# Quantised values of a feed-forward layer read as 16-bit integers out of their rounded words

## The edit

A rounded word holds MAGIC plus the whole number, and the low 16 bits of the word are that number as a signed integer. `codes` is a view of these halves: 16-bit integers, every second one. The pass that subtracts MAGIC and multiplies by the scale falls away for gate, up and the gated values; the scales go into the sigmoid's own scale and into the scalars of the next quantisation (`spread_product`). Of gate's roundings ScalarE now makes rows 1, 3 and 5. Up's roundings move behind the gating: row 0 right after it, rows 1 to 5 in turn with the roundings of the gated values. o is quantised by tiles of 128 tokens, two tiles ahead.

```diff
+        def codes(t):
+            return t.bitcast(I16).rearrange("p (n two) -> p n two", two=2)[:, :, 0]
...
# TensorE, down projection
                 for tb in range(QB):
-                    pe.wait_ge(sem("o_quantised"), tb + 1)
                     for k in range(TB):
+                        pe.wait_ge(sem("o_quantised"), tb * TB + k + 1)
...
# ScalarE
-                def whole(t, q):
-                    step(nc.scalar.activation(t, t, ACT.Identity, scale=qscale[:, q, 1:2], bias=magic[:, 0:1]))
-                    step(nc.scalar.activation(t, t, ACT.Identity, bias=magic[:, 1:2]))
+                def whole(t, q):
+                    return nc.scalar.activation(t, t, ACT.Identity, scale=qscale[:, q, 1:2], bias=magic[:, 0:1])
                 for r in range(RC):
-                    act.wait_ge(sem("gate_quantised"), r + 1)
+                    if r % 2:
+                        step(whole(gate[:, r, :], 2))
+                    else:
+                        act.wait_ge(sem("gate_quantised"), r // 2 + 1)
                     if r >= 2:
                         act.wait_ge(sem("gated"), r - 1)
-                    nc.scalar.activation(sig[r % 2], gate[:, r, :], ACT.Sigmoid).then_inc(sem("sigmoid_done"), 1)
+                    nc.scalar.activation(sig[r % 2], codes(gate[:, r, :]), ACT.Sigmoid, scale=qscale[:, 2, 0:1]).then_inc(sem("sigmoid_done"), 1)
                     act.wait_ge(sem("sigmoid_done"), r + 1)
                     nc.scalar.activation(sig[r % 2], sig[r % 2], ACT.Identity, scale=U16, bias=magic[:, 0:1]).then_inc(sem("sigmoid_rounded"), 1)
-                    whole(up[:, r, :], 1)
                     values1(3 * r, min(3 * r + 3, KT))
-                act.sem_inc(sem("up_quantised"), 1)
+                whole(up[:, 0, :], 1).then_inc(sem("up_quantised"), 1)
                 act.wait_ge(sem("gated_scaled"), 1)
-                for r in range(2, RC):
-                    whole(gate[:, r, :], 3)
-                    nc.scalar.activation(gate[:, r, :], gate[:, r, :], ACT.Copy, scale=qscale[:, 3, 0:1]).then_inc(sem("gated_quantised"), 1)
+                for r in range(1, RC):
+                    whole(gate[:, r, :], 3).then_inc(sem("gated_quantised"), 1)
+                    whole(up[:, r, :], 1).then_inc(sem("up_quantised"), 1)
...
# VectorE
+            def spread_product(tag, first, second, q):
+                step(v.tensor_reduce(amax1[:, 1:2], amax[:, 0, 0:RC], AX.X, ALU.max))
+                v.tensor_scalar(amax1[:, 0:1], amax1[:, 1:2], first, second, ALU.mult, ALU.mult).then_inc(sem("amax_made"), 1)
+                spread_max(tag, 1, q)
+                step(v.tensor_scalar(qscale[:, q, 1:2], qscale[:, q, 1:2], first, second, ALU.mult, ALU.mult))
...
-                def quantise_gate(r):
-                    step(whole(gate[:, r, :], gate[:, r, :], 2))
-                    back(gate[:, r, :], gate[:, r, :], 2).then_inc(sem("gate_quantised"), 1)
-                quantise_gate(0)
+                whole(gate[:, 0, :], gate[:, 0, :], 2).then_inc(sem("gate_quantised"), 1)
                 for r in range(RC):
-                    if r + 1 < RC:
-                        quantise_gate(r + 1)
+                    if r % 2 and r + 1 < RC:
+                        whole(gate[:, r + 1, :], gate[:, r + 1, :], 2).then_inc(sem("gate_quantised"), 1)
                     dve.wait_ge(sem("sigmoid_rounded"), r + 1)
                     step(v.tensor_scalar(sig[r % 2], sig[r % 2], MAGIC, U16 - 1, ALU.subtract, ALU.min))
-                    v.scalar_tensor_tensor(gate[:, r, :], sig[r % 2], 1.0 / U16, gate[:, r, :], ALU.mult, ALU.mult).then_inc(sem("gated"), 1)
+                    v.tensor_tensor(gate[:, r, :], codes(gate[:, r, :]), sig[r % 2], ALU.mult).then_inc(sem("gated"), 1)
...
-                spread_max("g", 1, 3)
+                spread_product("g", qscale[:, 2, 0:1], 1.0 / U16, 3)
                 dve.sem_inc(sem("gated_scaled"), 1)
-                for r in range(2):
-                    step(whole(gate[:, r, :], gate[:, r, :], 3))
-                    step(back(gate[:, r, :], gate[:, r, :], 3))
+                step(whole(gate[:, 0, :], gate[:, 0, :], 3))
                 for r in range(RC):
...
-                    step(v.scalar_tensor_tensor(gate[:, r, :], up[:, r, :], qscale[:, 1, 0:1], gate[:, r, :], ALU.mult, ALU.mult))
+                    step(v.tensor_tensor(gate[:, r, :], codes(gate[:, r, :]), codes(up[:, r, :]), ALU.mult))
...
-                def quantise_o(tb):
-                    o = gate[:, :, QW * tb:QW * tb + QW]
+                def quantise_o(t):
+                    o = gate[:, :, P * t:P * t + P]
                     step(whole(o, o, 4))
                     back(o, o, 4).then_inc(sem("o_quantised"), 1)
                 quantise_o(0)
-                for tb in range(QB):
-                    if tb + 1 < QB:
-                        quantise_o(tb + 1)
-                    for k in range(TB):
-                        t = tb * TB + k
-                        dve.wait_ge(sem("ffn0_down"), t + 1)
-                        v.tensor_tensor(x_res[:, t, :], x_res[:, t, :], ps[:, k % 4, 0:D], ALU.add).then_inc(sem("ffn0_done"), 1)
+                quantise_o(1)
+                for t in range(T):
+                    if t + 2 < T:
+                        quantise_o(t + 2)
+                    dve.wait_ge(sem("ffn0_down"), t + 1)
+                    v.tensor_tensor(x_res[:, t, :], x_res[:, t, :], ps[:, t % 4, 0:D], ALU.add).then_inc(sem("ffn0_done"), 1)
```

More of the change, by code:

```diff
@@ L14 @@
 I32 = mybir.dt.int32
+I16 = mybir.dt.int16
 ALU = mybir.AluOpType
@@ L1406, in back @@
                 return v.tensor_scalar(dst, src, MAGIC, qscale[:, q, 0:1], ALU.subtract, ALU.mult)
-            def row(t, r):
-                return t[:, ds(r, 1), :].rearrange("p a n -> p (a n)")
+            def spread_product(tag, first, second, q):
[3 more added lines that the diff above has]
+                step(v.tensor_scalar(qscale[:, q, 1:2], qscale[:, q, 1:2], first, second, ALU.mult, ALU.mult))
             x_pair = region(ARENA - 2 * D, 2 * D).rearrange("p (k d) -> p k d", k=2)
@@ L1458, in ffn0 @@
                     dve.wait_ge(sem("sigmoid_rounded"), r + 1)
                     step(v.tensor_scalar(sig[r % 2], sig[r % 2], MAGIC, U16 - 1, ALU.subtract, ALU.min))
-                    dve.wait_ge(sem("gate_quantised"), r + 1)
-                    v.scalar_tensor_tensor(gate[:, r, :], sig[r % 2], 1.0 / U16, gate[:, r, :], ALU.mult, ALU.mult).then_inc(sem("gated"), 1)
+                    v.tensor_tensor(gate[:, r, :], codes(gate[:, r, :]), sig[r % 2], ALU.mult).then_inc(sem("gated"), 1)
                     dve.wait_ge(sem("gated"), r + 1)
-                    v.tensor_reduce(amax[:, 0, r:r + 1], gate[:, r, :], AX.X, ALU.max, apply_absolute_value=True).then_inc(sem("gated_max"), 1)
@@ L1464, in ffn0 @@
-                dve.wait_ge(sem("gated_max"), RC)
-                v.tensor_reduce(amax1[:, 0:1], amax[:, 0, 0:RC], AX.X, ALU.max).then_inc(sem("amax_made"), 1)
-                spread_max("g", 1, 3)
+                    v.tensor_reduce(amax[:, 0, r:r + 1], gate[:, r, :], AX.X, ALU.max, apply_absolute_value=True).then_inc(sem("hidden_max"), 1)
+                dve.wait_ge(sem("hidden_max"), 2 * RC * QB + RC)
+                spread_product("g", qscale[:, 2, 0:1], 1.0 / U16, 3)
                 dve.sem_inc(sem("gated_scaled"), 1)
-                for r in range(2):
-                    step(whole(gate[:, r, :], gate[:, r, :], 3))
-                    step(back(gate[:, r, :], gate[:, r, :], 3))
+                step(whole(gate[:, 0, :], gate[:, 0, :], 3))
@@ L1471, in ffn0 @@
                 for r in range(RC):
[L1472 to L1475, removed]
-                    step(v.scalar_tensor_tensor(gate[:, r, :], up[:, r, :], qscale[:, 1, 0:1], gate[:, r, :], ALU.mult, ALU.mult))
+                    dve.wait_ge(sem("up_quantised"), r + 1)
+                    if r:
+                        dve.wait_ge(sem("gated_quantised"), r)
@@ L1477, in ffn0 @@
+                    step(v.tensor_tensor(gate[:, r, :], codes(gate[:, r, :]), codes(up[:, r, :]), ALU.mult))
                     v.tensor_reduce(amax[:, 0, r:r + 1], gate[:, r, :], AX.X, ALU.max, apply_absolute_value=True).then_inc(sem("o_max"), 1)
                 dve.wait_ge(sem("o_max"), RC)
-                v.tensor_reduce(amax1[:, 0:1], amax[:, 0, 0:RC], AX.X, ALU.max).then_inc(sem("amax_made"), 1)
-                spread_max("o", 1, 4)
-                def quantise_o(tb):
-                    o = gate[:, :, QW * tb:QW * tb + QW]
+                spread_product("o", qscale[:, 1, 0:1], qscale[:, 3, 0:1], 4)
```

## The computation

```python
def act_qdq(x):
    qmax = 2.0 ** (ACT_BITS - 1) - 1.0          # ACT_BITS = 16
    scale = jnp.maximum(jnp.max(jnp.abs(x)) / qmax, 1e-12)
    return jnp.clip(jnp.round(x / scale), -qmax - 1.0, qmax) * scale

def fixed_qdq_u16(x):
    scale = 1.0 / 65536.0
    return jnp.clip(jnp.round(x / scale), 0.0, 65535.0) * scale
...
x = act_qdq(x)
up = act_qdq(x @ lpbq_dequant(w_up).T)
gate = act_qdq(x @ lpbq_dequant(w_gate).T)
sig = fixed_qdq_u16(jax.nn.sigmoid(gate))
gate = act_qdq(gate * sig)
o = act_qdq(gate * up)
return o @ lpbq_dequant(w_down).T
```

## The kernel as it stood

| | us |
|---|---|
| median of 3 runs | 1609.74 (1606.87 to 1939.47) |
| profiled execution: time | 1607.49 |
| profiled execution: span | 1605.9 |
| TensorE busy (share of the span) | 1299.7 (81%) |
| ScalarE busy | 1022.5 (64%) |
| VectorE busy | 648.0 (40%) |

### One profiled run, no edit

The page is one execution under the profiler, slowest core; times in us unless marked ns, Lnnn a source line. Parts: engine busy times, 40 slices in busy tenths (PEclk is TensorE's granted clock), DMA queues, the critical chain, the costliest instruction groups (busy, mean ns, idle before and its releaser), DMA issues.

```text
span 1605.9 us, 29557 instructions
## 1 busy us (share of the span) xinstructions
PE 1299.7 (81%) x12278; PEld 588.0 (37%) x12279; DVE 648.0 (40%) x935; ACT 1022.5 (64%) x1255; POOL 128.9 (8%) x156
## 2 busy tenths in 40 slices
PE   7859999999996996309759999999993419999960
PEld 4323333333333443208423333333331305666640
DVE  4454554354445456794542123223226502222213
ACT  4549999999993335860369999999991102222210
POOL 1130000000000000000230000000000160000026
PEclk9979999999997997659879999999996559999995
DMA  7572231221110001003180000100005221111114
GB/s 270 210 263 75 87 95 53 83 73 53 53 42 1 1 0 43 0 14 118 45 296 31 30 15 2 42 2 2 2 2 234 101 95 37 46 46 46 46 46 137
DMA packets 46307, 113.89 MB, mean 71 GB/s; under 512 B 4761, under 2 KB 24857, under 8 KB 44986
## 3 DMA queue, kind: packets, MB, share of 16 engines
q1 hardware_dynamic: 39528, 92.48, 16.7%
q0 software_dynamic: 6368, 18.94, 3.6%
q10 hardware_dynamic: 290, 0.70, 0.1%
HBM read 70.68 MB, written 41.74 MB: 70 GB/s over the span
## 4 chain that ended last, share of the span: by engine, by line
PE 75%; DVE 8%; ACT 7%; POOL 4%; issue 3%; DMA 3%; DVEq 0%; POOLq 0%; SPq 0%; ACTq 0%
PE ps L680 23%; PE ps L693 21%; PE ps L839 9%; PE ps L788 5%; PE ps L856 4%; PE ps L806 3%; ACT streams L1034 2%; POOL xs L515 2%; POOL arena L530 2%; PE ps L707 2%; PE ps L566 2%; PE ps L609 1%; DMA arena<-stack_q 1%; PE ps L635 1%; PE ps L848 1%
## 5 line engine op out<-in xcount | busy, mean ns | idle before, releaser
L1034 ACT ACTIVATE streams<-ps 128x1024 f32<-128x1024 f32 x832 | 765.5, 1267 | 8.8 <-PE ps L680 8.2
L680 PE MATMUL ps<-arena 99*32 99x512 bf16 x6656 | 465.7, 383 | 13.8 <-DMA arena<-stack_q 13.7
L693 PE MATMUL ps<-streams,arena 128*32 128x512 f32 x3328 | 431.1, 593 | 1.0 <-ACT streams L1034 1.0
L680 PEld LDWEIGHTS ps<-arena 99*32 99x32 bf16 x6656 | 154.3, 96 | 419.4 <-ACT streams L1034 223.7
L839 PE MATMUL ps<-arena,streams 128*128 x312 | 142.8, 601 | 2.5 <-ACT streams L1102 2.5
L693 PEld LDWEIGHTS ps<-streams,arena 128*32 128x32 f32 x3328 | 101.6, 111 | 87.2 <-ACT streams L1034 2.8
L1324 DVE COPY streams<-ps 128x512 f32<-128x512 f32 x32 | 22.1, 691 | 274.6 <-PE ps L693 274.6
L1580 DVE TENSOR_TENSOR streams<-ps,streams 128x512 f32<-128x512 f32 x39 | 27.0, 692 | 224.3 <-ACT streams L1115 224.3
L1327 DVE RECIPROCAL streams<-streams 128x512 f32<-128x512 f32 x32 | 107.3, 3353 | 1.1
L1115 ACT ACTIVATE streams<-ps 128x512 f32<-128x512 f32 x39 | 23.3, 597 | 122.8 <-PE ps L839 122.8
L788 PE MATMUL ps<-streams 128*128 128x512 f32 x192 | 85.7, 608 | 3.0 <-ACT streams L1053 3.0
(11 more groups left out here) (218 smaller groups left out, 1193.9 us busy)
## 6 DMA issues: line engine op xcount, KB each, us to landing
arena<-stack_q SPq DMA_DIRECT2D x8, 1584.0 KB
arena<-stack_k SPq DMA_DIRECT2D x8, 1287.0 KB
stage<-in_mask_Bx1xSxS_if SPq DMA_DIRECT2D x16, 400.5 KB, 3.2
stage<-in_mask_Bx1xSxS_if SPq DMA_DIRECT2D x16, 400.0 KB, 3.2
stack_q<-w_ffn SPq DMA_DIRECT2D x8, 768.0 KB, 4.2
xs<-w_ffn POOLq DMA_DIRECT2D x1, 4992.0 KB, 19.2
streams<-xs SPq DMA_DIRECT2D x39, 128.0 KB, 2.0
ys<-w_in POOLq DMA_DIRECT2D x39, 128.0 KB, 2.0
```

The lines of the kernel that those rows point to most:

```text
L680: last = mm(ps[32 * c:32 * c + 32, 2 * b + i, :], k_stack[0:STACK + NPART, blk, h, at:at + 32], q_ring[0:STACK + NPART, qb % 2, h, :], sta ...
L693: last = mm(ps[32 * i:32 * i + 32, 6 + g % 2, :], v_aug[:, k, g // 2 * 4 + i, g % 2 * DK:g % 2 * DK + 32], ring[:, (2 * t + i // 2) % RING ...
L1034: nc.scalar.activation(ring[:, n % RING, :], ps[:, 2 * (n % 3):2 * (n % 3) + 2, :].rearrange("p b n -> p (b n)"), ACT.Exp, scale=DK ** -0. ...
```

## Measured

Change in run time: -1.0%.

The changed kernel takes 1590.79 us (median of 5 runs, 1589.44 to 1594.58) against 1607.5 us for the kernel before. The ratio is 0.9897, with a 95% interval from 0.9881 to 0.9914: 1.0% faster, some 17 us. One run of the kernel before, at 1939.47 us, is left out of the ratio.

The account below looks back on a forecast made before the run. The prediction took ScalarE's chain to bound the gating, VectorE the second stretch and TensorE the rest of the down projection. Savings of 15.5 + 3.9 + 2.4 less 0.8 made 21 us of about 1608: 1587 us, between 1581 and 1597.

Parts of the forecast that it names:

- Main cause: Gating, 619.51 to 683.50 us: ScalarE's chain, relieved of all up passes, takes 48.5 us instead of 64.0, 15.5 saved.
- the values' visits: Gating, four of six rows: ScalarE's copy, TensorE's 2.09 us, copy stay at about 2.85 us each, 11.8 us together.
- Passes on ScalarE: Gating: six sigmoids with their roundings stay at 3.9 us a row (23.5); three of gate's roundings add 6.0 us.
- Gated values and the product with up: Second stretch: VectorE makes one 1.30 us pass ahead instead of four, 3.9 us saved; its 4.6 us a row set the pace.
- longer exchange of the maximum: Two maximum exchanges get longer, costing some 0.4 us each, 0.8 us in the sum.
- First tile of o: Before the down projection: first matmul waits for two passes over 768 elements, not 3,072; 1.83 us each becomes 0.65, 2.4 saved.
- Down projection: After its first matmul's wait, the rest of the down projection stays TensorE's; no saving counted.
- The danger that was named: Reading every second 16-bit word halves the rate of VectorE's twelve products and the sigmoids: saving overdrawn by about 7 us, 1615.

## Looking back

### Why the prediction was right, and one step too large

The forecast was 1587 us, between 1581 and 1597, a gain of 21 us; measured were 1590.8 us and some 17.

- **Main cause, right.** The time fell because ScalarE's chain of passes sets the length of the gating, and up's passes left it: the gating went from 64.0 to 51.5 us. Two passes of 2.0 us in each of the five rows that count went out of the chain, 20.0 us. Three of gate's came in, 6.2 us, and one pass of VectorE ahead of the first sigmoid went, 1.3 us. With up's single rounding put back into ScalarE's gating loop the kernel took 1599.3 us, 8.0 us more in the gating. With VectorE's second pass over gate alone taken from the kernel before, the time stayed (1609.4 us, ratio 0.9996 with an interval from 0.9987 to 1.0006), and VectorE's wait for ScalarE rose from 13.5 to 20.7 us. What no run shows is up's passes gone with both of VectorE's passes over gate kept. In the kernel before, VectorE's five passes over a row sum to 8.4 us (1.28 + 1.29 + 1.23 + 2.29 + 2.29), or 50 us in six rows. By this estimate they would have filled nearly all of the 51.5 us, so the two parts of the change probably needed each other.
- **The term that was mis-sized: the values' visits.** In the gating ScalarE also visits the next attention's values four times: it copies what TensorE has made, waits for one more product and copies that. The sum gave 48.5 us for the gating, with each visit at 2.85 us, read from the kernel before; measured were 51.5. The first visit took 5.5 us. The context that these products read is asked for at 616.91 us, when TensorE has done its last hidden product. Its transfer ends at 625.18, and the third product at 630.70. Before, ScalarE came to its first visit at 630.15, after two passes over up, and found two products ready: up's passes had hidden the transfer. Without them ScalarE stood there at 625.58 and waited. With the visits moved one row later, the first took 2.9 us and the gating fell by 4.9 us. Of these the first visit accounts for 2.6; 1.9 came from two products at the higher clock, and some 0.35 from the last copy, now off the chain. The kernel took 1586.4 us, in runs from 1583.6 to 1590.9, so the 4.9 us stand on the trace of one execution.
- **Passes on ScalarE, slightly dearer.** The sigmoid rose from 1.91 to 2.00 us, 0.5 us in six; gate's roundings took 2.08 instead of 2.00, 0.2 us in three. With the 2.65 of the first visit (5.5 - 2.85) this is 3.4 us for a miss of 3.0. The three later visits, at 2.69 us from the end of the rounding before to the start of the next pass, give 0.5 of it back.
- **Gated values and the product with up, right.** VectorE makes one pass of 1.30 us ahead of the rows instead of four, and it sets the pace with 4.5 us a row; ScalarE's two passes a row, 4.0 us, stayed hidden beside it. With up's passes taken out of this stretch and put back into the gating it took 31.47 us, against 31.48 with them. 3.8 us came, with a longer exchange of the maximum in it; forecast were 3.5.
- **First tile of o, right.** A pass over 768 elements took 0.63 us, where 0.65 was the estimate. The stretch lost 1.8 us, against 2.0 forecast, since its exchange grew by 0.6 us instead of 0.4; the exchange ahead of it, counted with the gated values, grew by 0.5.
- **Down projection, 0.5 us longer, where no change was forecast.** Its 192 products took 44.22 us instead of 43.67, at a granted clock, over the products alone, of 0.94 instead of 0.95. With the same code for it, they took 43.88 us at 0.95 in the kernel with up's rounding put back and 43.17 at 0.97 in the one with the visits later. The 0.5 us lie within this spread and can't be put down to the change.
- **The danger that was named did not come.** The forecast feared that reading every second 16-bit word would halve the rate of VectorE's products and of the sigmoids. Reading this way costs VectorE nothing: 2293 ns against 2292 for the gating's product. The product with up took 2284 instead of 2344. The sigmoid took 2.00 us instead of 1.91.

On VectorE's products the Trainium skill, "VectorE: DVE Perf Modes", section "What auto-detection actually checks", says that a faster mode for 16-bit data needs every tensor to be 16-bit and the step to be 1 or -1, so that no gain was to be had from these views either; the trace agrees (2293 ns).

### What to carry to other kernels

A pass taken off the busiest engine's chain is worth its time only as far as the next thing is ready: ask for each item that follows it when its data arrive, since a price read from a trace can have a transfer hidden behind the work that goes. Work for a later stage that an engine does in passing is cheapest at the point where its inputs have already come; here one row later was enough. Idle time of the other engine, by line and releaser, shows beforehand which of its passes bring nothing when they alone are removed. It has to be asked again once the busiest engine's chain is shorter: here VectorE's wait ahead of each of the last four rows of the gating came down to between 0.45 and 1.79 us.

### What the runs showed of the hardware

ScalarE's price for 128 x 2048 elements went with the number of scale and bias operands that come from memory, and no dearer price for the 16-bit input shows. Before, the sigmoid from float32, with no scale from memory, took 1913 ns. A pass with one such operand took 2002, and up's rounding, with scale and bias both from memory, 2081. The sigmoid from 16-bit integers took 2003 ns, the price of one such operand, and it now reads its scale from memory. No run read the integers without that operand. The Trainium skill, "ScalarE: Activation LUTs", section "What ACT_TABLE_LOAD costs", says that each per-partition operand adds about 93 ns; the trace agrees roughly, with 89 for the first and 79 for the second.

TensorE's clock changed with a small shift of the work, in the one execution of each kernel that was traced. With ScalarE's visits to the values one row later TensorE worked for 5.43 us without a stop from 631.26 us and was idle for 1.30. The product of the next visit then ran at a granted clock of 1.00 (2.4 GHz), in 1.15 us. After an idle time of 5.05 us, ahead of the visit at 645.50, it took 2.09, at 0.50 (1.2 GHz). After 4.94 us of work from 645.91 us and 1.79 idle, the product of the last visit with three copies again took 1.15, at a clock of 1.00. In the changed kernel TensorE was idle for 5.06, 2.26 and 4.34 us ahead of its last three visits with three copies, and the product in each took 2.09, at a clock of 0.50.
